# Two convolutions and a block filter on Trainium2: the data of x and h one column further in their buffers

## The chip, the cores and the metric

The kernel runs on one core of a Trainium2 chip. The metric is the device time of one launch in microseconds, the median over the runs. TensorE, VectorE, ScalarE, GpSimd and SyncE are PE, DVE, ACT, POOL and SP in the profile; PEld is TensorE's load of weights.

## What is computed

The input x has shape (16, 16, 512, 512) in fp32: 16 images of 16 channels. The first layer is two 3x3 convolutions with padding, a ReLU between them, and x added to the result. The second takes differences of neighbours in a row, quantizes those of the first image, fits each 8x8 block of 16 channels to two base channels, and adds the filtered differences back to the rows.

```python
out = _conv2d_same(x, w1, b1)
out = jax.nn.relu(out)
out = _conv2d_same(out, w2, b2)
x = out + x
...
xc = x - x_left
In_max = jnp.abs(xc).max()
x1 = part_quant1(xc, In_max, BIT, en=1)
...
return rr + x_left
```

`x_left` is the row shifted by one column, and `rr` comes from the first image alone.

## The kernel before, in words

The work goes in 584 steps: 8 pairs of images times 73 tiles of 7 rows. A step holds 8 rows of 16 channels on the 128 partitions and the two images side by side along them. Six rows lie on partitions 0 to 95, and the two outer rows on the last 32.

Each convolution of a step is 18 matmuls (`conv` in the tensor block, L781, L783 and L785). The vertical taps are inside the 128x128 weights, so only three horizontal taps are left, `k` = 0, 1, 2. For each of two images and each tap there are three matmuls: high weights on the high part of the data, high weights on the low part, low weights on the high part. High and low are the two halves of an fp32 number (fp32r and the rest). The moving operand of tap `k` is 512 columns of a buffer, from column `15 + i * PITCH + k`, where `i` is the image in the step and `PITCH` is 528 columns (2,112 bytes). The buffers `xh`, `xl` (two slots each) and `h` (four slots, each with a high and a low half) have rows of `TW` = 1,072 columns (4,288 bytes). Image `i`'s data stand in columns 16 + 528 i to 527 + 528 i, and zeros to their left and right, which give the padding.

Who writes these buffers: ScalarE converts x into `xh` (`high`, L665) and the ReLU of the first convolution into the high half of `h` (`relu`, L703). GpSimd subtracts for `xl` (`low`, L605), VectorE for the low half of `h` (`low`, L983). All four use the helper `data`. SyncE copies the outer rows of `h` from one slot to the next (`seams`, L448), columns 16 to the end. The edge columns are zeroed once, at L624. ScalarE also puts the bias and the carried rows into PSUM ahead of each convolution (`start1` L680 and, by halves, L674; `start2` L696). VectorE adds x to the result (`y_of`, L965), takes the differences (L973) and their maxima (L978), and does the filter's sums.

TensorE's order is fixed in the code: convolution 1 of step t, then convolution 2 of step t - 3, from t = 0 to 586. At the start, while the first x is on its way, TensorE runs matmuls on a tile of zeros: 4 into each half of PSUM, P1 and P2, taking turns (L796, L797), and `WARM` = 16 more (L799). ScalarE's first seed waits for `bits_set`, which these count up.

Of the kernel before, what the change touches and what calls it, by code (L numbers as in the profile page):

```python
# [5 lines left out]
F32 = mybir.dt.float32  # L6
# [174 lines left out]


SETS = [(1, "f", 0), (1, "n", 1), (1, "n", 0), (2, "f", 0), (2, "n", 0), (2, "n", 1), (1, "f", 1), (2, "f", 1)]
WARM = 16


HALVES = {(1, 1): 1, (1, 2): 2, (1, 3): 3, (2, N - 3): 4, (2, N - 2): 5, (2, N - 1): 6}
# [41 lines left out]
def main_stage(p, tag, flag):  # L229
# [134 lines left out]

    def data(t, slot):

        return t[:, slot, 16:TW].rearrange("p (i w) -> p i w", i=2)[:, :, 0:W]

    def bank(P, s):

# [230 lines left out]
    @block.gpsimd  # L601
    def _(pool):
        def low(s):
            pool.wait_ge(x_high, s + 1)
            nc.gpsimd.tensor_tensor(out=data(xl, s % 2), in0=xt[:, s % XR, :, :], in1=data(xh, s % 2).bitcast(F32),  # L605
                                    op=ALU.subtract).then_inc(x_split, 1)

        def result(u):
            i = u.s % OR
            pool.wait_ge(y_done, u.s + 1)  # L610
            pool.wait_ge(r_in[u.s % RR], 16 * result_rows(u))
            if stored_rows(u.s - OR, i):
                pool.wait_ge(stored[i], 16 * stored_rows(u.s - OR, i))
            r = rt[:, u.s % RR, :].rearrange("p (a w) -> p a w", a=1).broadcast_to([128, 2, W])
            nc.gpsimd.tensor_tensor(out=ot[:, i, :, :], in0=yt[:, u.s % YR, :, 0:W], in1=r, op=ALU.add  # L615
                                    ).then_inc(added, 1)

        with only_if(pool, flag):
            if flag is None:
                nc.gpsimd.memset(zero[:, :].bitcast(F32), 0.0).then_inc(zeroed, 1)  # L620
                nc.gpsimd.memset(p.keep[:, :], 1.0).then_inc(masks, 1)
            for t in (xh, xl, hh, hl):
                for at in range(0, TW, PITCH):
                    nc.gpsimd.memset(t[:, :, at:at + 16].bitcast(F32), 0.0)  # L624
            nc.gpsimd.memset(yt[:, :, :, 0:1], 0.0).then_inc(edges, 1)
            pool.wait_ge(edges, 1)
            low(0)
            nc.gpsimd.memset(rt[:, :, :], 0.0).then_inc(edges, 1)
            pool.wait_ge(edges, 2)
            for t in range(N + LAG + 1):  # L630
                if t + 1 < N:
                    low(t + 1)
                if chunk_at(t, 3) is not None:
                    k = chunk_at(t, 3)
                    pool.wait_ge(c_quant, k + 1)
                    if k:
                        pool.wait_ge(c_chosen, k)
                    nc.gpsimd.tensor_tensor(out=cp[:, 0, :, :], in0=cd[:, k % 2, :, :], in1=ca[:, 0, :, :], op=ALU.mult
                                            ).then_inc(c_prod, 1)
                    nc.gpsimd.tensor_tensor(out=cp[:, 1, :, :], in0=cd[:, k % 2, :, :], in1=ca[:, 1, :, :], op=ALU.mult  # L640
                                            ).then_inc(c_prod, 1)
                if chunk_at(t, 6) is not None:
                    k = chunk_at(t, 6)
                    pool.wait_ge(c_coeff, k + 1)
                    nc.gpsimd.tensor_tensor(out=pix(cp[:, 0]), in0=pix(ca[:, 0]), in1=wide(st[:, C1, :]), op=ALU.mult
                                            ).then_inc(c_term1, 1)
                    nc.gpsimd.tensor_tensor(out=pix(cp[:, 1]), in0=pix(ca[:, 1]), in1=wide(st[:, C2, :]), op=ALU.mult
                                            ).then_inc(c_term2, 1)
                u = t - LAG - 1
                if u >= HELD * TILES:  # L650
                    result(STEPS[u])
            pool.wait_ge(max_parts, 1)
            nc.gpsimd.partition_all_reduce(p.amax[:, :], part[:, 0:1], 128, bass.bass_isa.ReduceOp.max
                                           ).then_inc(max_done, 1)
            pool.wait_ge(max_done, 1)

    @block.scalar
    def _(act):
# [46 lines left out]
        with only_if(act, flag):  # L705
            if flag is None:
                of = p.b1.rearrange("(a c) -> a c", a=1)
                act.dma_start(p.bias1[:, 2:3], of.broadcast_to([8, C])).then_inc(bias1_in, 16)
                act.wait_ge(cleared, 1)
                load_taps(act, 1, 0, slice(1, None, 2))  # L710
                act.wait_ge(zeroed, 1)
                nc.scalar.activation(spark[:, :], zero[:, 0:1].bitcast(F32), ACT.Copy)
            act.wait_ge(edges, 1)
            high(0)
            if flag is None:
                act.wait_ge(bits_set, 8)
                act.wait_ge(bias1_in, 16)
            start1(STEPS[0])
            if flag is None:
                act.wait_ge(cleared, 2)  # L720
                load_taps(act, 1, 1, slice(4, None))
            for t in range(N + LAG):
                u = t - LAG
                if flag is None and u == 0:
                    act.wait_ge(bias2_set, 4)
                    act.wait_ge(bits_set, 8 + WARM)
                if 0 <= u < N:
                    start2(STEPS[u])
                if t + 1 < N:
                    high(t + 1)  # L730
                if stage_of(BASE_AT, t, 4) is not None:
                    j = BASE_AT[t - 4]
                    act.wait_ge(b_in, 32 * (j + 1))
                    act.wait_ge(scaled, 1)
                    nc.scalar.activation(db[:, :, :, :], db[:, :, :, :], ACT.Copy, bias=MAGIC, scale=inv
                                         ).then_inc(b_scaled, 1)
                    act.wait_ge(b_scaled, j + 1)
                    if j:
                        act.wait_ge(b_stored, 48 * j)
                    nc.scalar.activation(ab[:, :, :, :], db[:, :, :, :], ACT.Copy, bias=-MAGIC).then_inc(b_quant, 1)  # L740
                if chunk_at(t, 9) is not None:
                    k = chunk_at(t, 9)
                    act.wait_ge(c_err, k + 1)
                    nc.scalar.activation(cp[:, 1, :, :], cp[:, 1, :, :], ACT.Square).then_inc(c_err2, 1)
                if chunk_at(t, 10) is not None:
                    k = chunk_at(t, 10)
                    act.wait_ge(c_chosen, k + 1)
                    if k:
                        act.wait_ge(rr_stored, 16 * k)
                    nc.scalar.activation(cr[:, :, :], cd[:, k % 2, :, :], ACT.Copy, scale=lsb).then_inc(c_raw, 1)  # L750
                if chunk_at(t, 2) is not None:
                    k = chunk_at(t, 2)
                    act.wait_ge(c_in, 48 * (k + 1))
                    nc.scalar.activation(cd[:, k % 2, :, :], cd[:, k % 2, :, :], ACT.Copy, bias=MAGIC, scale=inv
                                         ).then_inc(c_scaled, 1)
                    act.wait_ge(c_scaled, k + 1)
                    nc.scalar.activation(cd[:, k % 2, :, :], cd[:, k % 2, :, :], ACT.Copy, bias=-MAGIC
                                         ).then_inc(c_quant, 1)
                if flag is None and t == 0:
                    act.wait_ge(bias1_set, 4)  # L760
                if t + 1 < N:
                    start1(STEPS[t + 1])
                if t < N:
                    relu(t)

    @block.tensor
    def _(pe):
        def conv(P, bank, slot, high, low, c, u, done, seeded):
# [4 lines left out]
            for i in range(2):  # L773
# [3 lines left out]
                    pe.wait_ge(seeded, u.s + 1)  # L777
                out = P[:, 2 * bank + i, :]
                for k in range(3):
                    at = 15 + i * PITCH + k  # L780
                    nc.tensor.matmul(out, wh[:, k, :], high[:, slot, at:at + W], start=False, stop=False,  # L781
                                     skip_group_check=True)
                    nc.tensor.matmul(out, wh[:, k, :], low[:, slot, at:at + W], start=False, stop=False,  # L783
# [8 lines left out]
        with only_if(pe, flag):  # L792
            if flag is None:
                pe.wait_ge(zeroed, 1)
                for i in range(4):
                    nc.tensor.matmul(P1[:, i, :], zero[:, 0:128], zero[:, :], start=True, stop=True).then_inc(bits_set, 1)  # L796
                    nc.tensor.matmul(P2[:, i, :], zero[:, 0:128], zero[:, :], start=True, stop=True).then_inc(bits_set, 1)  # L797
                for i in range(WARM):
                    nc.tensor.matmul(P2[0:INNER, i % 4, :], zero[:, 0:INNER], zero[:, :], start=True, stop=True  # L799
                                     ).then_inc(bits_set, 1)  # L800
            pe.wait_ge(edges, 1)
            for t in range(N + LAG):
                if t < N:
# [345 lines left out]
```

## Time and profile before

| | before |
|---|---|
| median of 3 runs | 4930.13 us (4929.83 to 4933.68) |
| the profiled execution's own time | 4928.53 us |
| its span | 4926.6 us |
| granted TensorE clock, mean | 0.998 |
| TensorE busy | 99% |
| VectorE busy | 87% |
| GpSimd busy | 59% |
| ScalarE busy | 53% |

The span runs from the first to the last instruction. Matmuls are pipelined: each is shown with a duration of some 390 ns and the next one starts before it ends, so the interval from start to start tells more than the duration does. The granted clock is a share of TensorE's full clock.

### The profile page before, as it was taken

Reading aid. Unit: us, or ns where it says so; the run is one execution under the profiler, and the core shown is the slowest. Engines: PE = TensorE matmul, PEld = TensorE weight load, DVE = VectorE, ACT = ScalarE, POOL = GpSimd, SP = SyncE. Lnnn points to the kernel's source line nnn. Section 1 sums busy time; section 2 is a strip of 40 time slices with the busy share of each in tenths; the row PEclk is TensorE's granted clock in tenths of the full one; section 3 lists DMA queues with packets and bytes.
Section 4 is the critical chain, followed back from the end, with each engine's and each line's share of the span. In section 5 each row is a group of like instructions: output and inputs, shape, how many; then the busy total and the mean of one; then the engine's idle time right before and its main releaser. Section 6 shows DMA issues by size and latency. Waiting matters only on the chain. (4 is left out here: it accounts for less than half of the span.)

```text
span 4926.6 us, 60692 instructions
## 1 busy us (share of the span) xinstructions
PE 4889.5 (99%) x21048; PEld 3957.3 (80%) x21048; DVE 4272.7 (87%) x3620; ACT 2634.8 (53%) x2488; POOL 2929.5 (59%) x1098
## 2 busy tenths in 40 slices
PE   8999999999999999999999999999999999999998
PEld 7888888888888888788888888888888888888886
DVE  5778888889888889999788888888888888888876
ACT  4555555555555555555555555555555555555553
POOL 2234444444444446777666766676667666766665
PEclk9999999999999999999999999999999999999999
DMA  5667776666666667777688888888888888888864
GB/s 124 173 171 189 187 178 160 166 163 168 158 166 162 166 156 179 186 192 186 188 256 254 262 260 261 259 255 260 260 261 255 260 260 260 255 260 260 261 172 132
DMA packets 666501, 1032.47 MB, mean 210 GB/s; under 512 B 198218, under 2 KB 263754, under 8 KB 666186
## 3 DMA queue, kind: packets, MB, share of 16 engines
q1 hardware_dynamic: 665218, 1028.41, 75.7%
q8 instruction: 171, 2.80, 0.2%
q14 instruction: 144, 1.18, 0.1%
q10 hardware_dynamic: 968, 0.08, 0.0%
HBM read 546.37 MB, written 403.88 MB: 193 GB/s over the span
## 5 line engine op out<-in xcount | busy, mean ns | idle before, releaser
L605 POOL TENSOR_TENSOR xl_a<-xt_a,xh_a 128x1024 fp32r<-128x1024 f32 x584 | 1425.2, 2440 | 1966.2 <-ACT xh_a L665 1958.6
L781 PE MATMUL P<-xh_a,w1hn 128*128 128x512 f32 x3456 | 1364.4, 395 | 5.4 <-POOL xl_a L605 5.4
L783 PE MATMUL P<-h_a,w2hn 128*128 128x512 f32 x3456 | 1363.9, 395 | 0.0
L783 PE MATMUL P<-xl_a,w1hn 128*128 128x512 f32 x3456 | 1361.7, 394 | 0.0
L781 PE MATMUL P<-h_a,w2hn 128*128 128x512 f32 x3456 | 1356.4, 392 | 5.0 <-issue 2.7
L785 PE MATMUL P<-h_a,w2ln 128*128 128x512 f32 x3456 | 1359.4, 393 | 0.0
L785 PE MATMUL P<-xh_a,w1ln 128*128 128x512 f32 x3456 | 1358.2, 393 | 0.0
L973 DVE TENSOR_TENSOR diff_a<-yt_a 128x1024 f32<-128x1024 f32 x584 | 1311.1, 2245 | 5.2
L696 ACT ACTIVATE P<-P,bias,keep 128x1024 f32<-128x1024 f32 x573 | 674.7, 1178 | 1149.9 <-PE P L785 1149.9
L680 ACT ACTIVATE P<-P,bias,keep 128x1024 f32<-128x1024 f32 x573 | 673.9, 1176 | 1054.4 <-PE P L785 1032.0
L615 POOL TENSOR_TENSOR ot_a<-yt_a,rt_a 128x1024 f32<-128x1024 f32 x365 | 1201.7, 3292 | 16.2 <-DVE yt_a L965 15.3
L965 DVE TENSOR_TENSOR yt_a<-P,xt_a 128x1024 f32<-128x1024 f32 x584 | 714.0, 1223 | 485.0 <-ACT P L696 334.6
L983 DVE SCALAR_TENSOR_TENSOR h_a<-P,h_a 128x1024 fp32r<-128x1024 f32 x584 | 710.8, 1217 | 107.8 <-ACT h_a L703 107.8
L781 PEld LDWEIGHTS P<-xh_a,w1hn 128*128 128x128 f32 x3456 | 650.8, 188 | 159.7 <-POOL xl_a L605 6.3
L781 PEld LDWEIGHTS P<-h_a,w2hn 128*128 128x128 f32 x3456 | 647.3, 187 | 160.2 <-issue 6.3
L785 PEld LDWEIGHTS P<-xh_a,w1ln 128*128 128x128 f32 x3456 | 651.3, 188 | 154.2
L783 PEld LDWEIGHTS P<-xl_a,w1hn 128*128 128x128 f32 x3456 | 649.5, 188 | 151.8
L785 PEld LDWEIGHTS P<-h_a,w2ln 128*128 128x128 f32 x3456 | 650.6, 188 | 149.8
L783 PEld LDWEIGHTS P<-h_a,w2hn 128*128 128x128 f32 x3456 | 648.1, 188 | 150.9
L978 DVE TENSOR_REDUCE maxes_a<-diff_a 128x1 f32<-128x1024 f32 x584 | 705.7, 1208 | 0.0
L665 ACT ACTIVATE xh_a<-xt_a 128x1024 fp32r<-128x1024 f32 x584 | 611.5, 1047 | 13.8 <-DMA xt_a<-in_x 13.8
L703 ACT ACTIVATE h_a<-P 128x1024 fp32r<-128x1024 f32 x584 | 594.0, 1017 | 2.9 <-PE P L785 2.9
(117 smaller groups left out, 1682.0 us busy)
## 6 DMA issues: line engine op xcount, KB each, us to landing
xt_a<-in_x SPq DMA_DIRECT2D x1168, 192.0 KB, 3.5
out<-ot_a SPq DMA_DIRECT2D x730, 192.0 KB, 2.7
fy_a<-y_scratch SPq DMA_DIRECT2D x96, 1024.0 KB, 6.6
out<-fy_a SPq DMA_DIRECT2D x96, 1024.0 KB, 6.5
y_scratch<-yt_a SPq DMA_DIRECT2D x438, 192.0 KB, 2.7
h_a<-h_a SPq DMA_DIRECT2D x576, 132.0 KB, 3.3
xt_a<-in_x SPq DMA_DIRECT2D x1168, 64.0 KB, 3.1
rt_a<-rr_scratch SPq DMA_DIRECT2D x365, 192.0 KB, 3.0
```

The source lines that it names most:

```text
L605: nc.gpsimd.tensor_tensor(out=data(xl, s % 2), in0=xt[:, s % XR, :, :], in1=data(xh, s % 2).bitcast(F32), op=ALU.subtract).then_inc(x_spli ...
L615: nc.gpsimd.tensor_tensor(out=ot[:, i, :, :], in0=yt[:, u.s % YR, :, 0:W], in1=r, op=ALU.add).then_inc(added, 1)
L665: nc.scalar.activation(data(xh, s % 2), xt[:, s % XR, :, :], ACT.Copy).then_inc(x_high, 1)
L680: nc.scalar.activation(bank(P1, u.s), bank(P1, u.s + 1), ACT.Identity, bias=p.bias1[:, kind:kind + 1], scale=0.0 if u.first else p.keep[:, ...
L696: nc.scalar.activation(bank(P2, u.s), bank(P2, u.s + 1), ACT.Identity, bias=p.bias2[:, kind:kind + 1], scale=0.0 if u.first else p.keep[:, ...
L781: nc.tensor.matmul(out, wh[:, k, :], high[:, slot, at:at + W], start=False, stop=False, skip_group_check=True)
L783: nc.tensor.matmul(out, wh[:, k, :], low[:, slot, at:at + W], start=False, stop=False, skip_group_check=True)
L785: last = nc.tensor.matmul(out, wl[:, k, :], high[:, slot, at:at + W], start=False, stop=(k == 2), skip_group_check=True)
L965: nc.vector.tensor_tensor(out=yt[:, i, :, 1:W + 1], in0=bank(P2, u.s), in1=xt[:, u.s % XR, :, :], op=ALU.add).then_inc(y_done, 1)
L973: nc.vector.tensor_tensor(out=diff[:, d, :, :], in0=yt[:, i, :, 1:W + 1], in1=yt[:, i, :, 0:W], op=ALU.subtract).then_inc(y_diff, 1)
L978: nc.vector.tensor_reduce(maxes[:, u.s:u.s + 1], diff[:, u.s % DR, :, :], op=ALU.max, axis=AX.XY, apply_absolute_value=True).then_inc(y_ma ...
L983: nc.vector.scalar_tensor_tensor(out=data(hl, s % HR), in0=bank(P1, s), scalar=0.0, in1=data(hh, s % HR).bitcast(F32), op0=ALU.max, op1=AL ...
```

## The change

All data of `xh`, `xl` and `h` stand one column further, and the streams of the taps begin at columns 16, 17 and 18 (plus 528 for the second image) in place of 15, 16 and 17. The zeroed edge is one column wider, 17 from each multiple of 528, or up to the row's end. Apart from that, the start-up matmuls differ: 4 on P1, then 28 of 508 columns on P2, of which 12 read the zeros from column 0, 8 from column 1 and 8 from column 3, then 4 of 512 columns on P2. ScalarE's first seed waits for a count of 4 in place of 8.

```diff
-WARM = 16
+WARM = 28
...
     def data(t, slot):
 
-        return t[:, slot, 16:TW].rearrange("p (i w) -> p i w", i=2)[:, :, 0:W]
+        return t[:, slot, 1:1 + 2 * PITCH].rearrange("p (i w) -> p i w", i=2)[:, :, 16:16 + W]
...
                 for at in range(0, TW, PITCH):
-                    nc.gpsimd.memset(t[:, :, at:at + 16].bitcast(F32), 0.0)
+                    nc.gpsimd.memset(t[:, :, at:min(at + 17, TW)].bitcast(F32), 0.0)
...
             if flag is None:
-                act.wait_ge(bits_set, 8)
+                act.wait_ge(bits_set, 4)
                 act.wait_ge(bias1_in, 16)
...
                 for k in range(3):
-                    at = 15 + i * PITCH + k
+                    at = 16 + i * PITCH + k
...
                     nc.tensor.matmul(P1[:, i, :], zero[:, 0:128], zero[:, :], start=True, stop=True).then_inc(bits_set, 1)
+                for at, count in ((0, 12), (1, 8), (3, 8)):
+                    for i in range(count):
+                        nc.tensor.matmul(P2[:, i % 4, 0:W - 4], zero[:, 0:128], zero[:, at:at + W - 4], start=True,
+                                         stop=True).then_inc(bits_set, 1)
+                for i in range(4):
                     nc.tensor.matmul(P2[:, i, :], zero[:, 0:128], zero[:, :], start=True, stop=True).then_inc(bits_set, 1)
-                for i in range(WARM):
-                    nc.tensor.matmul(P2[0:INNER, i % 4, :], zero[:, 0:INNER], zero[:, :], start=True, stop=True
-                                     ).then_inc(bits_set, 1)
```

TensorE's order at the very start of the program, the one place where its instructions move (`P` is PSUM, the rows with `xh_a` are the first convolution):

```order
@@ -1,12 +1,6 @@
 L766 UNCONDITIONAL_BRANCH
-L796 MATMUL P<-zero_a 128x512
-L797 MATMUL P<-zero_a 128x512
-L796 MATMUL P<-zero_a 128x512
-L797 MATMUL P<-zero_a 128x512
-L796 MATMUL P<-zero_a 128x512
-L797 MATMUL P<-zero_a 128x512
-L796 MATMUL P<-zero_a 128x512
-L797 MATMUL P<-zero_a 128x512
-L799 MATMUL P<-zero_a 96x512 x16
+L796 MATMUL P<-zero_a 128x512 x4
+L799 MATMUL P<-zero_a 128x508 x28
+L802 MATMUL P<-zero_a 128x512 x4
 L781 MATMUL P<-xh_a,w1hf 128x512
 L783 MATMUL P<-xl_a,w1hf 128x512
```

The matmuls on zeros become 36 in place of 24, the clearing of P2 moves behind the others, and everything from the first convolution on keeps its order.

GpSimd's fills of the edges, ahead of its first work on x:

```order
 L621 MEMSET keep 128x2
-L624 MEMSET xh_a 128x2x16 x3
-L624 MEMSET xl_a 128x2x16 x3
-L624 MEMSET h_a 128x4x16 x6
+L624 MEMSET xh_a 128x2x17 x2
+L624 MEMSET xh_a 128x2x16
+L624 MEMSET xl_a 128x2x17 x2
+L624 MEMSET xl_a 128x2x16
+L624 MEMSET h_a 128x4x17 x2
+L624 MEMSET h_a 128x4x16
+L624 MEMSET h_a 128x4x17 x2
+L624 MEMSET h_a 128x4x16
 L625 MEMSET yt_a 128x6
```

There are as many fills as before, two of each three one column wider.

## Rows read from the trace of the kernel before

**Rows 1.** The page: span, then busy time, share and instructions of two engines.
```profile
span 4926.6 us, 60692 instructions
...
PE 4889.5 (99%) x21048; PEld 3957.3 (80%) x21048; DVE 4272.7 (87%) x3620; ACT 2634.8 (53%) x2488; POOL 2929.5 (59%) x1098
```

**Rows 2.** Windows of the whole program, core 0; the columns are in the first line.
```profile
core 0: us, PE busy (x) PEld busy (x) DVE busy (x) ACT busy (x) POOL busy (x), PEclk, DMA share, GB/s
...
400.00:1800.00 1400.00, 1400.00 (x6037) 1134.16 (x6037) 1248.39 (x1440) 814.35 (x774) 629.34 (x258) 1.00 0.69 168
1850.00:2350.00 500.00, 497.16 (x2141) 401.69 (x2140) 474.64 (x489) 287.45 (x272) 381.71 (x148) 1.00 0.74 186
2400.00:4880.00 2480.00, 2480.00 (x10694) 2009.07 (x10693) 2161.07 (x1285) 1268.51 (x1188) 1720.78 (x595) 1.00 0.84 250
```

**Rows 3.** Timeline of PE, 2014 to 2023 us: first matmul of each tap.
```profile
2014.56 0.39 PE L781 MATMUL P<-h_a,w2hn 128*128 128x512 f32 x1
...
2015.24 0.39 PE L781 MATMUL P<-h_a,w2hn 128*128 128x512 f32 x1
...
2015.94 0.40 PE L781 MATMUL P<-h_a,w2hn 128*128 128x512 f32 x1
...
2016.65 0.40 PE L781 MATMUL P<-h_a,w2hn 128*128 128x512 f32 x1
...
2017.35 0.39 PE L781 MATMUL P<-h_a,w2hn 128*128 128x512 f32 x1
...
2018.05 0.39 PE L781 MATMUL P<-h_a,w2hn 128*128 128x512 f32 x1
...
2018.75 0.39 PE L781 MATMUL P<-xh_a,w1hn 128*128 128x512 f32 x1
...
2019.44 0.40 PE L781 MATMUL P<-xh_a,w1hn 128*128 128x512 f32 x1
...
2020.13 0.39 PE L781 MATMUL P<-xh_a,w1hn 128*128 128x512 f32 x1
...
2020.84 0.40 PE L781 MATMUL P<-xh_a,w1hn 128*128 128x512 f32 x1
...
2021.53 0.39 PE L781 MATMUL P<-xh_a,w1hn 128*128 128x512 f32 x1
...
2022.23 0.39 PE L781 MATMUL P<-xh_a,w1hn 128*128 128x512 f32 x1
...
2022.93 0.39 PE L781 MATMUL P<-h_a,w2hn 128*128 128x512 f32 x1
```

**Rows 4.** Timeline of PE, 6.2 to 8.6 us: the start-up matmuls on zeros.
```profile
5.86 2.93 PE L799 MATMUL P<-zero_a 128*96 128x512 f32 x12
```

**Rows 5.** Groups of instructions by line, the engines that write or read moved data.
```profile
L605 POOL TENSOR_TENSOR xl_a<-xt_a,xh_a 128x1024 fp32r<-128x1024 f32 x584 | 1425.2, 2440 | 1966.2 <-ACT xh_a L665 1958.6 <-issue 7.3
...
L965 DVE TENSOR_TENSOR yt_a<-P,xt_a 128x1024 f32<-128x1024 f32 x584 | 714.0, 1223 | 485.0 <-ACT P L696 334.6 <-issue 148.4 <-PE P L785 2.0
...
L983 DVE SCALAR_TENSOR_TENSOR h_a<-P,h_a 128x1024 fp32r<-128x1024 f32 x584 | 710.8, 1217 | 107.8 <-ACT h_a L703 107.8
...
L665 ACT ACTIVATE xh_a<-xt_a 128x1024 fp32r<-128x1024 f32 x584 | 611.5, 1047 | 13.8 <-DMA xt_a<-in_x 13.8
```

**Rows 6.** Waits: who waited for whom, us in total, times, longest.
```profile
PE P L781 <- POOL xl_a L605: 8.3, 3, 4.5
```

**Rows 7.** Timeline of PE and ACT: the start, and the last matmul.
```profile
4.88 4.14 PE L799 MATMUL P<-zero_a 128*96 128x512 f32 x16
...
11.93 0.47 PE L781 MATMUL P<-xh_a,w1hf 128*128 128x512 f32 x1 [2.91 <-POOL xl_a L605]
...
16.87 0.75 ACT L674 ACTIVATE P<-P,bias,keep 128x512 f32<-128x512 f32 x1 [4.48 <-DVE bias L1022]
...
17.77 0.47 PE L781 MATMUL P<-xh_a,w1hn 128*128 128x512 f32 x1
...
4905.61 0.40 PE L785 MATMUL P<-h_a,w2ln 128*128 128x512 f32 x1
```

## The prediction

> **What bounds the kernel now.** I read the page first. TensorE is busy for 99% of the span, VectorE for 87%, and ScalarE and GpSimd for little more than half of it [rows 1]. A busy TensorE is only an occupied one, so the second view is the table of windows. In the undisturbed stretches there are 6,037 matmuls in 1,400 us and 10,694 in 2,480 us, at a granted clock of 1.00 (the 2.4 GHz level), which is 231.9 ns from the start of one matmul to the start of the next in both [rows 2]. The waits say the same: TensorE waited three times for the low parts of x, 8.3 us in all [rows 6]. Between the first matmul of the convolutions at 11.93 us and the last at 4905.61 us [rows 7] lie 21,023 intervals of 232.8 ns on average. So the time is the number of matmuls times their interval, and nothing else that the change touches is near the path. One nanosecond per matmul is 21 us, 0.43% of the run; a change of 0.2%, about what a measurement of this kernel can tell from none, is 9.9 us or 0.47 ns per matmul.
>
> The third view is where the 231.9 ns come apart. Six matmuls share each tap's column range, three for each image. The starts of each tap's first matmul in one pair of convolutions [rows 3] give for taps 0, 1 and 2, added over four groups of three, 2.76, 2.79 and 2.82 us, or 230.0, 232.5 and 235.0 ns per matmul. The rows are rounded to 10 ns, so I took the same intervals over the whole run between the two matmuls of [rows 7], leaving out 34 above 300 ns: tap 0 **229.7**, tap 1 **231.0**, tap 2 **235.2 ns** (6,993 to 7,002 intervals each). The pattern repeats within about 1 ns from step to step. The matmuls on zeros at the start, whose operand begins at the first byte of its buffer, are a fourth case: 12 of them from 5.86 us take 2.93 us, and without the 0.39 us of the last one that is 11 intervals of 230.9 ns [rows 4].
>
> Rows and buffers are whole multiples of 64 bytes, so a stream's start can be counted in such a piece. Before, taps 0, 1, 2 begin at columns 15, 16, 17: bytes 60, 0 and 4, and 2,048 bytes further they end in a piece of which they use 15, 16 and 1 columns. Tap 2, with one column in its last piece, is the dear one.
>
> **The change part by part.** *The streams of the taps.* They move to bytes 0, 4 and 8 in all 21,024 matmuls, 7,008 per tap. If the interval goes with the byte, byte 0 stays at 231.0 and byte 4 at 235.2 ns, now on taps 0 and 1. Byte 60 at 229.7 is given up for byte 8, which the trace doesn't show. Its nearest rows are byte 4 (one column in the last piece) at 235.2 and byte 60 (15 columns there, or three if the piece has 16 bytes) at 229.7. With two columns there, byte 8 lies between them, and neither is clearly nearer: by address it is byte 4, by a small piece's filling it is as near to three as to one. I take the middle, 232.4 ns. A set of three then costs 231.0 + 235.2 + 232.4 = 698.6 in place of 695.9 ns, and 2.7 x 7,008 is **+19 us**. The ends are 0 us (byte 8 at 229.7) and +38.5 us (byte 8 at 235.2, 5.5 x 7,008). Nothing excludes a gain, since tap and byte are tied together in this trace; the second rival prices it.
>
> *The writers of those buffers.* ScalarE's conversion of x (1,047 ns), GpSimd's difference (2,440 ns) and VectorE's low part of h (1,217 ns) now write and read one column further [rows 5]. VectorE's sum into y already writes from column 1 of its buffer, and takes 1,223 ns, 6 more than the aligned write [rows 5]. I cost the shift at 0 to 6 ns each, 0 us on the path: TensorE never waited for them in the steady part. The thinnest cover is the window from 1,850 to 2,350 us, where VectorE is busy for 474.6 of 500 us [rows 2]; over its 60 steps 0.42 us each are free there, 70 times those 6 ns. If that cover were gone, TensorE would wait at the low part of x or of h, once per step. The seams' transfers move the same columns 16 to the end, at the same size.
>
> *The zeroed edges.* The twelve edge fills on GpSimd stay twelve, eight of them 17 columns wide in place of 16. They are done once, and TensorE's first convolution waits for the low part of x, which waits for ScalarE's conversion, long behind them. 0 us.
>
> *The start-up matmuls.* There are 36 in place of 24. Twelve more at 231 ns are 2.8 us, and TensorE stood idle for 2.91 us before its first convolution [rows 7]; they just fit. Filling the gap may keep the clock up: the first convolution took 17.77 - 11.93 = 5.84 us, where 18 x 0.232 would be 4.18. But these 1.7 us don't come back, because the second convolution also needs ScalarE's seed, which waited for the bias until 16.87 us and takes 0.75 us, to 17.62 [rows 7]. That is 0.15 us before the 17.77 at which TensorE went on. Term: 0 us, with -0.2 and +0.5 us (fillers that outlast the gap) as its ends. ScalarE's first seed now waits for four fillers and not for eight; it began behind its own conversion, after both.
>
> The sum is 4,928.5 (the profiled execution's own time) + 19 = 4,948 us. The median of the runs stands 1.6 us above that execution, so I say **4,949 us**.
>
> **A rule against the trace.** Tap 0 has a single column in its first 16 bytes, tap 2 one in its last, and only tap 2 is dear. The Trainium skill's page "SBUF — State Buffer", section "Specifications (TRN2)", says that lines have 16 bytes and that an access needs two hits or more in a line to run at full bandwidth. By that rule both taps should pay before, and only the middle one after, so the sum would be a gain, where mine is a loss. The trace agrees for tap 2 and not for tap 0.
>
> **The rivals.** *First: no change, the interval goes with the place of the tap.* The third tap may be dear for a reason other than its address, for instance because it is last before the output moves to another bank, or every stream off byte 0 may cost alike, whichever byte it is. Two of three are off it before and after. For it: all three matmuls of tap 2 are dearer in both convolutions, and the last convolution of the run, with little else running, shows a pattern of its own. Against it: nothing but the address is known to differ. Time 4,930 us, a chance of 0.34, which also holds byte 8 near its low end.
>
> *Second, on the other side: a lone column at either end costs, and fewer streams have one.* Streams that begin at an odd column (two of three before, one after) average (229.7 + 235.2)/2 = 232.4 ns against 231.0 for the even one. One stream fewer of that kind saves 1.4 x 7,008 = 10 us; if its price is what tap 2 shows over tap 1, 4.2 ns, it saves 29 us. It decides once the new tap 2 falls by more than the new tap 1 rises. Against it: tap 0 is odd and the cheapest of all, cheaper than zeros read from byte 0. I take the middle, 20 us: 4,910 us, a chance of 0.26. The skill's rule above leads here.
>
> *Third: the writers slow down.* It needs 0.42 us more per step on VectorE to show, a third of its 1,217 ns. Each 0.1 us per step beyond that would add some 6 us over those 60 steps. A chance of 0.02, counted with slower.
>
> **How the numbers follow.** Byte 8 dear enough for over 9.9 us (above 231.1 ns) has 0.38, and with the writers slower comes to 0.40. Its own range is 4,940 to 4,968. The rival without a change has 0.34 (within 0.2%) and the gain 0.26. The range of 8 in 10 reaches up to byte 8 at byte 4's price, 4,968, and down to a little past the middle of the gain, 4,908; the rest of the gain and a price above byte 4's are left out.
>
> **What the profile after would show.** Right: tap 0 near 231, tap 1 near 235, tap 2 at 232 or more, a mean interval of 232.9 ns, with 34 or so longer gaps as before. No change: the third tap stays near 235 and the first near 230. Gain: tap 2 falls to 231 or below while tap 1 stays under 235. The start-up matmuls at the clock's upper level also show the bytes, 12, 8 and 8 of them at bytes 0, 4 and 12. What would make me wrong altogether: idle time ahead of TensorE's matmuls in every step, or a mean interval that moves while all three taps move together.

## The result and the profile after

The changed kernel takes **4961.43 us** (median of 3 runs, 4960.68 to 4961.85), before took 4930.13 us. The ratio is 1.006, with a 95% interval of 1.0047 to 1.0074: slower by 31 us.

The page of the changed kernel, its span and busy times:

```profile
span 4959.6 us, 60716 instructions
...
PE 4923.3 (99%) x21060; PEld 3976.0 (80%) x21060; DVE 4141.6 (84%) x3620; ACT 2638.7 (53%) x2488; POOL 2663.5 (54%) x1098
```

The span has grown by 33.0 us, and TensorE is busy for 99% of it as before [rows 1]. VectorE fell from 4272.7 to 4141.6 us and GpSimd from 2929.5 to 2663.5 us: two engines off the path became quicker, and the kernel slower. The windows of the same undisturbed stretches, in the columns of [rows 2]:

```profile
400.00:1800.00 1400.00, 1400.00 (x5999) 1131.47 (x5998) 1203.48 (x1432) 809.97 (x769) 548.74 (x255) 1.00 0.69 167
...
2400.00:4880.00 2480.00, 2480.00 (x10626) 2004.36 (x10625) 2075.19 (x1278) 1262.30 (x1180) 1587.16 (x591) 1.00 0.84 249
```

In 1,400 us TensorE starts 5,999 matmuls where it started 6,037, and 10,626 in place of 10,694 in 2,480 us, at the same granted clock of 1.00. So in these stretches a matmul takes 233.4 ns from start to start, not 231.9, and TensorE is busy throughout. The timeline of TensorE for one pair of convolutions, the first matmul of each tap, in the manner of [rows 3]:

```profile
2014.84 0.39 PE L781 MATMUL P<-xh_a,w1hn 128*128 128x512 f32 x1
...
2015.53 0.39 PE L781 MATMUL P<-xh_a,w1hn 128*128 128x512 f32 x1
...
2016.24 0.39 PE L781 MATMUL P<-xh_a,w1hn 128*128 128x512 f32 x1
...
2016.93 0.40 PE L781 MATMUL P<-xh_a,w1hn 128*128 128x512 f32 x1
...
2017.63 0.40 PE L781 MATMUL P<-xh_a,w1hn 128*128 128x512 f32 x1
...
2018.34 0.39 PE L781 MATMUL P<-xh_a,w1hn 128*128 128x512 f32 x1
...
2019.04 0.40 PE L781 MATMUL P<-h_a,w2hn 128*128 128x512 f32 x1
...
2019.74 0.40 PE L781 MATMUL P<-h_a,w2hn 128*128 128x512 f32 x1
...
2020.44 0.39 PE L781 MATMUL P<-h_a,w2hn 128*128 128x512 f32 x1
...
2021.14 0.40 PE L781 MATMUL P<-h_a,w2hn 128*128 128x512 f32 x1
...
2021.85 0.40 PE L781 MATMUL P<-h_a,w2hn 128*128 128x512 f32 x1
...
2022.56 0.39 PE L781 MATMUL P<-h_a,w2hn 128*128 128x512 f32 x1
...
2023.24 0.39 PE L781 MATMUL P<-xh_a,w1hn 128*128 128x512 f32 x1
```

From each row to the next are three matmuls. Taps 0, 1, 2 take 2.80, 2.83 and 2.77 us for twelve, or 233.3, 235.8 and 230.8 ns each. The dear tap is now the middle one, the one at byte 4. Over the whole run, with the intervals above 300 ns left out:

```
ns from start to start      tap 0           tap 1           tap 2           mean
before                      229.7 (byte 60) 231.0 (byte 0)  235.2 (byte 4)  231.95
changed                     232.7 (byte 0)  236.0 (byte 4)  231.7 (byte 8)  233.43
```

1.48 ns times 20,990 intervals is 31.1 us, as much as the difference of the medians (31.3 us). The spans of the profiled executions differ by 33.0 us: 2.2 us more lie in the 33 or 34 pauses above 300 ns, and the first convolution starts 0.3 us earlier.

Each tap's figure is a mean over the twelve matmuls that it has in a pair of convolutions, and over all steps. The intervals form a pattern over the 36 matmuls of a pair of convolutions, and matmuls of the same byte differ in it: before, the twelve of byte 12 (in 16) average 227.9 to 233.3 ns each, those of byte 0 227.1 to 235.0, those of byte 4 230.9 to 239.9. This is no noise, for the same 36 averages come back within 0.15 ns in e5, and in the convolutions of e4 and e10. So a price by byte, here and below, is a mean and not what each matmul pays. The start of TensorE's program:

```profile
3.17 7.35 PE L799 MATMUL P<-zero_a 128*128 128x508 f32 x28
...
10.36 1.09 PE L802 MATMUL P<-zero_a 128*128 128x512 f32 x4
...
11.61 0.47 PE L781 MATMUL P<-xh_a,w1hf 128*128 128x512 f32 x1 [0.16 <-issue]
```

The matmuls on zeros fill the gap that stood there [rows 7], and the first convolution starts at 11.61 us in place of 11.93. The streams from column 1 and from column 3 of the zeros have rows of their own when the timeline is cut at their times (the first holds one matmul of the group ahead of it):

```profile
6.40 2.28 PE L799 MATMUL P<-zero_a 128*128 128x508 f32 x9
...
8.52 2.00 PE L799 MATMUL P<-zero_a 128*128 128x508 f32 x8
```

The second row is the eight from column 3, byte 12: without the last one's 0.39 us they take 1.61 us for seven intervals, 230 ns. The first has the last stream from byte 0 and the eight from byte 4: 1.89 us for eight intervals, 236 ns, of which the first is that of the stream from byte 0. The difference between the bytes is there when the convolutions have not begun.

### The profile page after: what moved, and what is told of

Same layout as the page of the kernel before. It is cut to its first block and busy times, and to the rows that moved or that the text cites. A ratio compares the mean times of both kernels' runs of the same rounds, so it can differ in the third digit from the quotient of the medians.

```text
span 4959.6 us, 60716 instructions
## 1 busy us (share of the span) xinstructions
PE 4923.3 (99%) x21060; PEld 3976.0 (80%) x21060; DVE 4141.6 (84%) x3620; ACT 2638.7 (53%) x2488; POOL 2663.5 (54%) x1098
## 5 line engine op out<-in xcount | busy, mean ns | idle before, releaser
L605 POOL TENSOR_TENSOR xl_a<-xt_a,xh_a 128x1024 fp32r<-128x1024 f32 x584 | 1169.9, 2003 | 2262.3 <-ACT xh_a L665 2254.9
L975 DVE TENSOR_TENSOR diff_a<-yt_a 128x1024 f32<-128x1024 f32 x584 | 1256.5, 2152 | 5.2
L985 DVE SCALAR_TENSOR_TENSOR h_a<-P,h_a 128x1024 fp32r<-128x1024 f32 x584 | 711.6, 1219 | 178.8 <-ACT h_a L703 178.8
L665 ACT ACTIVATE xh_a<-xt_a 128x1024 fp32r<-128x1024 f32 x584 | 614.6, 1052 | 15.0 <-DMA xt_a<-in_x 15.0
```

The lines of the kernel that those rows point to most:

```text
L665: nc.scalar.activation(data(xh, s % 2), xt[:, s % XR, :, :], ACT.Copy).then_inc(x_high, 1)
L975: nc.vector.tensor_tensor(out=diff[:, d, :, :], in0=yt[:, i, :, 1:W + 1], in1=yt[:, i, :, 0:W], op=ALU.subtract).then_inc(y_diff, 1)
L985: nc.vector.scalar_tensor_tensor(out=data(hl, s % HR), in0=bank(P1, s), scalar=0.0, in1=data(hh, s % HR).bitcast(F32), op0=ALU.max, op1=AL ...
```

## The experiments

All are edits of the kernel before. Wherever data move by s columns, the edit is that of the change with s for 1: the helper `data`, the zeroed edges 16 + s columns wide, and the taps from column 15 + s. The intervals given by tap come from the starts of all matmuls of a run, intervals above 300 ns left out. Bytes are counted in 16.

### e1 and e2: three columns and two

```diff
-        return t[:, slot, 16:TW].rearrange("p (i w) -> p i w", i=2)[:, :, 0:W]
+        return t[:, slot, 3:3 + 2 * PITCH].rearrange("p (i w) -> p i w", i=2)[:, :, 16:16 + W]
...
-                    nc.gpsimd.memset(t[:, :, at:at + 16].bitcast(F32), 0.0)
+                    nc.gpsimd.memset(t[:, :, at:min(at + 19, TW)].bitcast(F32), 0.0)
...
-                    at = 15 + i * PITCH + k
+                    at = 18 + i * PITCH + k
```

This is the edit of e1; e2 has 2, 18 and 17 in place of 3, 19 and 18.

> The kernel before with all data of xh, xl and h three columns further, so that taps 0, 1, 2 begin at bytes 8, 12, 0 of a 16-byte piece (8, 12, 16 of a 64-byte one); the start-up is that of before. Theory A (the price goes with the byte in 16; byte 4 is the dear one): no stream starts at byte 4, so the mean interval is about (231.7 + 229.7 + 231.8)/3 = 231.1 ns, 0.9 ns under before, 18 us faster: 4912 us. Theory B (the price goes with the tap's place or any stream off byte 0 costs alike): one stream in three on byte 0, as before, 4930 us. Theory C (a set pays for how many columns it is shifted against the writers or the seams): slower than the changed kernel, above 4961 us.

Measured: 4917.11 us against 4931.32 us of before on the same chip, ratio 0.9973 (0.9963 to 0.9983). The taps at bytes 8, 12, 0 take 231.7, 230.8 and 231.5 ns, 231.30 on average. This is the one arrangement without a stream at byte 4, and no tap is at 235. The windows of e1:

```profile
400.00:1800.00 1400.00, 1400.00 (x6055) 1140.02 (x6054) 1250.08 (x1442) 817.83 (x777) 630.03 (x259) 1.00 0.69 169
...
2400.00:4880.00 2480.00, 2480.00 (x10724) 2019.48 (x10723) 2163.70 (x1288) 1272.24 (x1191) 1720.68 (x595) 1.00 0.84 250
```

6,055 and 10,724 matmuls, 18 and 30 more than before in the same time [rows 2]. Theory B and C fall: place cannot explain it, since the third tap lost its 235 ns, and three columns of shift are not worse than one. The gain is 14 us, where the sum of single prices gave 18.

> The same with two columns: bytes 4, 8, 12, and no stream at byte 0. Theory A: (235.6 + 231.7 + 229.7)/3 = 232.3 ns, 0.4 ns over before, about 4938 us, with tap 0 as the dear one. Theory B (any stream off byte 0 costs alike): three of three are off it, dearer than both kernels, about 4960 to 4975 us. Theory C: between the changed kernel and e1.

Measured: 4949.05 us, ratio 1.0037 (1.0023 to 1.0052). Bytes 4, 8, 12 take 234.9, 233.4 and 230.6 ns, 232.96 on average. The dear one is the first tap, as theory A says, but theory A's time of 4938 us is missed by 11: byte 8 is 1.7 ns dearer here than on the changed kernel, and byte 12 0.9 ns dearer than byte 60 before. Theory B's 4960 or more isn't reached.

### e3 and e8: the same bytes in 16, others in 64

The same edit with 4 and with 15 columns.

> The same with four columns: bytes 12, 16, 20, that is the bytes 12, 0, 4 of before if a piece has 16 bytes, but 12, 16, 20 in place of 60, 0, 4 if it has 64. Theory A with 16-byte pieces: the time and the three intervals of before, 4930 us, tap 2 dear. Theory A with 64-byte pieces: other intervals, by more than 1 ns on some tap. Theory B: 4930 us.

Measured: 4936.83 us, ratio 1.0011 (1.0001 to 1.0021). Taps 230.4, 231.0 and 235.2 ns, mean 232.23. Two of three are those of before to 0.1 ns, the first is 0.7 ns dearer at byte 12 of 64 than at byte 60. That is 5 us, about what the time is above the 4930 us expected for 16-byte pieces; the 1 ns expected for pieces of 64 bytes is not reached either.

> The kernel before with all data fifteen columns further: taps 0, 1, 2 begin at bytes 56, 60, 0 of a 64-byte piece, the same as 8, 12, 0 of a 16-byte one, as in e1. If only the byte in 16 counts: e1's time, 4912 to 4922 us. If the place in 64 bytes counts as the zeros of e4 have it (233.4, 226.9 and 229.2 at columns 14, 15 and 16): 229.8 ns on average, 45 us faster than before, 4886 us.

Measured: 4919.11 us, ratio 0.9974 (0.9964 to 0.9984); the taps take 232.6, 230.5 and 231.1 ns, mean 231.39. This is e1's time, not 4886 us. Both say that in the kernel the byte in 16 sets most of a tap's mean, and that the place in 64 moves it by 1 ns at most. The low values that e4 has at columns 15 and 16 don't carry over.

### e4: streams of zeros from every column

```diff
+                for i, at in enumerate(SINGLE):
+                    nc.tensor.matmul(P2[:, i // 9 % 4, :], zero[:, 0:128], zero[:, at:at + W], start=True, stop=True
+                                     ).then_inc(bits_set, 1)
```

`SINGLE` holds each of the columns 0 to 16 and 32 twelve times; a like loop runs the sets of three taps.

> The kernel before with a longer start-up: on a tile of zeros 12 matmuls of 512 columns from each of the columns 0 to 16 and 32, then five sets in the order of the convolutions (three matmuls each from columns s, s+1, s+2, six times over, s = 15 to 19). Nothing else runs on TensorE, and hardly anything on the other engines. Theory A: by column, about 229 ns at columns 0, 4, 8, 16, 32, 8 ns more at 1, 5, 9, 13, and between them for the others; the sets then follow before, changed, e2, e1, e3 in the order of their means. Theory B: all of the columns 1 to 15 but the multiples of four alike, or all alike. Theory C (contention with the writers): no difference by column here. The span grows by some 110 us of start-up.

Measured: 5028.29 us in one run, the longer start-up included. The mean interval in ns, the first of each twelve left out:

```
byte in 16    columns and means
0             0: 228.9   4: 232.1   8: 233.5   12: 232.3   16: 229.2   32: 231.8
4             1: 236.5   5: 240.0   9: 234.7   13: 233.2
8             2: 233.2   6: 233.5   10: 233.9  14: 233.4
12            3: 228.9   7: 226.7   11: 229.8  15: 226.9
```

With nothing else on TensorE and hardly anything on the other engines, the bytes still differ, by 8 ns between the means of byte 12 (228.1) and byte 4 (236.1). That excludes theory B, and contention with the writers (theory C) as what makes the bytes differ. The full kernel agrees: in the trace of before, matmuls at the same one of the 36 positions take on average the same within 0.2 ns whether GpSimd or VectorE is at work beside them or not. Columns of the same byte spread, though: those of byte 0 from 228.9 to 233.5 ns, those of byte 4 from 233.2 to 240.0, so the bytes are apart in their means and not column by column. Byte 8 stands at 233.5, between its neighbours. Twelve matmuls of the very same stream don't take the same time: at column 4 the intervals go 227, 235, 235, 230 and again, at column 5 they stay at 240. So a mean over twelve is a mean over a small repeating pattern. The five sets of three taps came out at 235.2, 233.1, 233.0, 231.8 and 231.8 ns for s = 15 to 19. The order that theory A wanted isn't there: the set of before is the dearest of the five here, and in the kernel it is the second cheapest of them. Sets of zeros are no measure of the kernel below 3 ns.

### e5: the start-up alone

```diff
-WARM = 16
+WARM = 28
...
-                act.wait_ge(bits_set, 8)
+                act.wait_ge(bits_set, 4)
```

and the loops of the changed start-up, as in the change.

> The kernel before with the changed start-up alone (36 matmuls on zeros, ScalarE's first seed behind 4 of them), data and taps where they were. My theory: the start-up is worth nothing, within 1 us of before, 4930 us, the mean interval of the taps stays at 231.9 to 232.0 ns. Rival: the start-up carries part of the 31 us, because the convolutions fall into another repeating pattern after another beginning: over 4935 us with another mean interval.

Measured: 4931.98 us against 4931.31, ratio 0.9999 (0.9989 to 1.0008), mean interval 231.95 ns. The start-up is worth nothing that can be measured, and the three taps are at 229.7, 231.0 and 235.2 ns, those of before.

### e6 and e9: one convolution at a time

```diff
+        off = 1 if t is xh or t is xl else 0
+        return t[:, slot, off:off + 2 * PITCH].rearrange("p (i w) -> p i w", i=2)[:, :, 16:16 + W]
...
-                    at = 15 + i * PITCH + k
+                    at = (16 if c == 1 else 15) + i * PITCH + k
```

e9 is the reverse, with `h` moved and x's buffers where they were.

> The kernel before with only xh and xl moved by one column (convolution 1 alone), h where it was. My theory (the price is that of the stream read, matmul by matmul): convolution 1 takes the intervals of the changed kernel (233.8 ns on average) and convolution 2 keeps those of before (231.9), so the time is about 4930 + 1.8 x 10,512 ns = 4949 us. Rival (the two convolutions' patterns hang together, or the writes into h cost): convolution 2's intervals move as well by more than 0.5 ns, or the time is outside 4944 to 4953 us.

> The kernel before with only h moved by one column (convolution 2 alone), the complement of e6. If the two convolutions add up, e6 gave 6 us of the changed kernel's 31, so this one gives the other 25: 4955 to 4957 us. If each convolution pays for its own streams alone, by the changed kernel's intervals, 4930 + 1.2 x 10,512 ns = 4943 us, and convolution 1 stays at 231.98 ns. If the pattern carries over from one to the other, as e6 hints, convolution 1's interval moves by over 0.3 ns though its bytes stay.

Measured: e6 4936.99 us, ratio 1.0012 (1.0002 to 1.0021); e9 4951.03 us, ratio 1.0037 (1.0023 to 1.0051). The windows of e6, then of e9:

```profile
400.00:1800.00 1400.00, 1400.00 (x6025) 1134.29 (x6024) 1208.80 (x1439) 813.45 (x773) 551.87 (x257) 1.00 0.69 168
...
2400.00:4880.00 2480.00, 2480.00 (x10673) 2009.22 (x10672) 2078.40 (x1283) 1266.94 (x1186) 1593.41 (x593) 1.00 0.84 250
```

```profile
400.00:1800.00 1400.00, 1400.00 (x6014) 1132.84 (x6013) 1244.52 (x1436) 811.84 (x771) 622.93 (x255) 1.00 0.69 168
...
2400.00:4880.00 2480.00, 2480.00 (x10651) 2006.75 (x10650) 2157.38 (x1279) 1265.49 (x1184) 1712.69 (x592) 1.00 0.84 250
```

e6 starts 6,025 and 10,673 matmuls in these stretches, e9 6,014 and 10,651; by all intervals that is 232.41 and 232.87 ns. (The execution of e9 that was profiled took 4963.43 us, 12 us above its median, with 67 pauses above 300 ns in place of some 30; the intervals leave these out.)

```
ns, mean of the three taps     convolution 1    convolution 2
before                         231.98           231.92
e6, x moved                    233.52 (+1.5)    231.31 (-0.6)
e9, h moved                    232.45 (+0.5)    233.30 (+1.4)
changed, both moved            233.77 (+1.8)    233.09 (+1.2)
```

The convolution whose bytes move becomes dearer each time, by about what it shows in the changed kernel. But the other one moves too, though its bytes stay, and in e6 it becomes cheaper. Both my expectations that each pays for itself (4949 and 4943 us) are missed, and what the rival said of the other convolution's interval came about; the rival does not say how one convolution acts on the other, and no run shows it. In e6, fifteen of convolution 1's eighteen positions take what they take in the changed kernel within 0.1 ns, and only the first three, right behind convolution 2, differ. Together the two give 6 + 20 = 26 of the 31 us, so that e9's other expectation, 4955 to 4957 us by addition, is missed too.

### e7, e11 and e12: the order of the streams

```diff
-                for k in range(3):
+                for n, k in enumerate((2, 1, 0)):
```

e7 does this to before and e11 to e1, e12 puts the pass outside and the tap inside:

```diff
+                for n, (w, data_part) in enumerate(((wh, high), (wh, low), (wl, high))):
+                    for k in range(3):
+                        at = 15 + i * PITCH + k
+                        last = nc.tensor.matmul(out, w[:, k, :], data_part[:, slot, at:at + W], start=False,
+                                                stop=(n == 2 and k == 2), skip_group_check=True)
```

> The kernel before with the taps of each image in the order 2, 1, 0, so the streams begin at bytes 4, 0, 60 in this order; nothing else differs. Byte theory: the first three matmuls of each nine are now the dear ones (about 235), the last three the cheap ones (about 230), and the time stays within 0.2% of 4930 us. Place theory: the last three stay dear at about 235 whatever they read. Neighbour theory (a stream pays for what follows it): the mean interval moves by over 0.5 ns, over 10 us.

Measured: 4944.03 us, ratio 1.0027 (1.0017 to 1.0037). In order of time the bytes 4, 0, 12 take 236.1, 231.4 and 230.4 ns, mean 232.60. The dear stream goes with its byte to the first place, so the place theory is out. The mean rises by 0.65 ns although the three streams are the same, which is what the neighbour theory expected. The weights of the taps change their order along with the streams, and no run separates the two.

> e1 with the taps of each image in the order 2, 1, 0, so bytes 0, 12, 8 of 16. If only the bytes count, e1's time, 4917 us, within 5 us. If descending order costs by itself, as e7 (13 us over before) could be read, about 4930 us.

Measured: 4929.29 us, ratio 0.9996 (0.9986 to 1.0005). Bytes 0, 12, 8 take 231.0, 231.3 and 233.3 ns, mean 231.86, 0.56 above e1. So the reversed order costs 12 or 13 us in both kernels.

> The kernel before with the nine matmuls of an image in the order pass outside, tap inside: each stream's neighbours are now those of the other two taps, bytes 12, 0, 4, 12, 0, 4, and so on. If a stream pays for its own byte alone: 231.9 ns, 4930 us within 5, the third of each three dear at about 235. If what follows or precedes it counts, the mean moves by over 0.3 ns, over 6 us.

Measured: 4961.06 us, ratio 1.0066 (1.0049 to 1.0083). The windows of e12:

```profile
400.00:1800.00 1400.00, 1400.00 (x6002) 1130.20 (x6001) 1241.34 (x1434) 809.74 (x770) 624.50 (x255) 1.00 0.69 168
...
2400.00:4880.00 2480.00, 2480.00 (x10630) 2002.12 (x10629) 2156.91 (x1277) 1260.08 (x1181) 1710.97 (x591) 1.00 0.84 249
```

6,002 and 10,630 matmuls, nearly the counts of the changed kernel, with the very bytes of before. Bytes 12, 0, 4 take 233.4, 231.5 and 235.1 ns. Byte 4 costs what it costs before; byte 12 costs 3.7 ns more than before. Its place right behind byte 4 does not explain that: before, the four matmuls of byte 12 that stand right behind one of byte 4 average 230.2 ns, and the eight behind one of their own byte 229.4. As large as the change itself, this is an effect of order alone, but of which order is open, since the weights and the high and low parts of the data also take turns differently here.

### e10: other lengths and fewer weights

```diff
+PLAN = [(s, n, 128) for s in range(4) for n in (512, 510, 508, 506, 504)] + [(s, 512, m) for m in (64, 32) for s in range(4)]
...
+                for s, n, m in PLAN:
+                    for i in range(12):
+                        nc.tensor.matmul(P2[0:m, i % 4, 0:n], zero[:, 0:m], zero[:, s:s + n], start=True, stop=True
+                                         ).then_inc(bits_set, 1)
```

> The kernel before with a longer start-up on zeros: 12 matmuls each from the columns 0, 1, 2, 3 with lengths 512, 510, 508, 506 and 504, then 512 columns with 64 and with 32 weight columns. If the price is that of a lone column in the last piece of 16 bytes (my reason for tap 2), the dear ones are start 1 with 512, 508 and 504 and start 3 with 510 and 506, and start 1 with 510 and 506 is cheap. If it is that of the first piece's filling, start 1 is dear at every length, by about 5 to 8 ns over start 3. If the weights' loads collide with the stream, the differences by start shrink with 64 and 32 weight columns; if not, they stay.

Measured: 4989.56 us in one run. Mean intervals in ns (* marks a stream that ends with one column in its last 16 bytes; the first group ran while the clock rose and is left out):

```
start, byte    512     510     508     506     504     512, 64 weights   512, 32 weights
0, byte 0      -       226.8   228.4   228.7   228.3   230.3             231.6
1, byte 4      235.8*  233.5   236.3*  226.5   231.5*  234.7*            236.6*
2, byte 8      233.6   234.5   233.5   233.4   229.5   230.1             231.8
3, byte 12     228.9   230.1*  226.6   230.4*  226.7   228.8             228.5
```

On average, streams with a lone column at the end are 4.5 ns dearer at start 1 (234.5 with it, 230.0 without) and 2.9 ns at start 3 (230.3 and 227.4). With the same end, start 1 is still dearer than start 3, by 2.6 ns or more on average. That favours my reason for the dear tap in part, with a price at the end and one at the beginning, but does not show it: each is a mean of two or three lengths, 504 columns with a lone last one (231.5) are cheaper at start 1 than 510 without (233.5), and at start 2, where no stream ends with one column, the lengths differ by 5 ns as well. Byte 8 is dear with two columns at either end, and for that I have no reason. Fewer weight columns leave byte 4 and byte 12 where they were within about 1 ns, so the loads of weights don't cause the difference between those two; byte 8 falls by 2 to 3.5 ns. And 504 columns take no less than 510 (228.3 against 226.8 at start 0).

## Why the prediction held, and where it missed

**What bounds the kernel** held: TensorE has some 34 pauses above 300 ns before and after, and the time moved with the interval, 1.48 ns times the count, for all but 2 us.

**The interval goes with the byte** held in kind, for the means of a tap. The dear stream went from the third place to the middle with byte 4 (235.2 to 236.0 ns), to the first in e2 and e7, and away in e1 and e8. In the seven kernels that read byte 4 with one tap in both convolutions it lies between 234.9 and 236.1 ns, and no other byte's tap reaches that. For a single convolution this is less sharp: in e12 byte 12 takes 235.3 ns in convolution 1, and in e2 byte 4 takes 233.8.

**The size of the step missed.** I gave +2.7 ns to a set of three, all of it for byte 8 in place of byte 60, and kept byte 0 at 231.0 and byte 4 at 235.2. Measured are +2.0 ns for that exchange (231.7 against 229.7), +1.7 for byte 0 and +0.8 for byte 4. That is 14, 12 and 5 us, and the forecast of 19 us fell short by 12. Two misses of opposite sign stand behind this: the one term that was priced, byte 8, came out 5 us under its price, and the two that were put at nothing brought 17 us. The failed step is "byte 0 stays at 231.0 and byte 4 at 235.2 ns, now on taps 0 and 1". The signs named beforehand show the same: tap 2, which was to be at 232 ns or more, is at 231.7, and tap 0, which was to stay near 231, is at 232.7. So the forecast had the direction from the right mechanism, but that the size came out so near is in part luck: the priced term alone gives 14 of the 31 us. A stream's interval hangs on what stands around it too: in e12 the bytes of before in another order cost as much as the changed bytes in theirs, and in e6 and e9 a convolution moved whose bytes had not. The 31 us are thus shown as a sum over taps, but how much of byte 0's 12 us is due to its new neighbours and how much to the pattern as a whole stays open.

**The writers** held at 0 us on the path. ScalarE's conversion takes 1,052 ns against 1,047, and VectorE's write into h 1,219 against 1,217. GpSimd became quicker, which I had not thought of, below.

**The start-up** held at 0 us: e5.

**The rivals.** The first (the place of the tap, or all streams off byte 0 alike) is excluded by e1, e4 and e7. The second said that fewer streams with a lone column would be faster; the kernel got slower, in part because byte 8, which has two columns at each end, is dearer than byte 60, which has one at its beginning (231.7 against 229.7 ns). In e10 streams with a lone last column are 3 to 4.5 ns dearer on average, with single lengths that go against it. The Trainium skill's "SBUF — State Buffer", section "Specifications (TRN2)", wants two hits or more in each line of 16 bytes for full bandwidth. The measurements agree on average for the last line of a stream and not for the first, and byte 8 decides against it as the rule of this change. The third, slower writers, did not come.

**A faster version** than both is e1: three columns further and no stream at byte 4, 14 us under before (ratio 0.9973, 0.9963 to 0.9983). e8 gives 12 us.

## What to carry to other kernels

Where TensorE is bound by its streams of fp32r data, look at the interval from start to start for each operand address, not at the duration of a matmul: the streams of the three taps share their lines of the page, and differ by 5 ns of 230. Average over the whole repeating pattern, since single matmuls of one byte lie up to 9 ns apart. Before moving data, price every byte that a sliding tap will use, in the kernel itself, since the order of the streams counts as much as the byte (e12: 30 us with the bytes of before). If three neighbouring columns have to be read, the set that leaves out byte 4 of 16 was the cheapest here.

## What the runs showed beyond that

GpSimd's difference of 128x1024 elements goes with the byte as well, the other way round. The groups of the changed kernel:

```profile
L975 DVE TENSOR_TENSOR diff_a<-yt_a 128x1024 f32<-128x1024 f32 x584 | 1256.5, 2152 | 5.2
...
L605 POOL TENSOR_TENSOR xl_a<-xt_a,xh_a 128x1024 fp32r<-128x1024 f32 x584 | 1169.9, 2003 | 2262.3 <-ACT xh_a L665 2254.9 <-issue 7.3
...
L985 DVE SCALAR_TENSOR_TENSOR h_a<-P,h_a 128x1024 fp32r<-128x1024 f32 x584 | 711.6, 1219 | 178.8 <-ACT h_a L703 178.8
```

It takes 2,003 ns with the data of xh and xl at byte 4, against 2,440 at byte 0 [rows 5], and VectorE's differences take 2,152 ns in place of 2,245:

```profile
L973 DVE TENSOR_TENSOR diff_a<-yt_a 128x1024 f32<-128x1024 f32 x584 | 1311.1, 2245 | 5.2
```

Their buffers did not move. They are quick in just the runs in which GpSimd's difference is (2,145 to 2,152 ns in the changed kernel, e2 and e6, 2,237 to 2,269 in all the others); no run shows why. e6, with x's buffers alone moved, and then e9, with h's alone:

```profile
L606 POOL TENSOR_TENSOR xl_a<-xt_a,xh_a 128x1024 fp32r<-128x1024 f32 x584 | 1171.0, 2005 | 2235.5 <-ACT xh_a L667 2228.2 <-issue 7.2
```

```profile
L606 POOL TENSOR_TENSOR xl_a<-xt_a,xh_a 128x1024 fp32r<-128x1024 f32 x584 | 1424.1, 2439 | 1978.4 <-ACT xh_a L667 1970.9 <-issue 7.4
```

So it is xh's and xl's address that counts: 2,005 and 2,439 ns. Data at byte 8 (e2) take 2,001 ns; at byte 12 (e1, e8) 2,428 and 2,431 ns. In a kernel that GpSimd bounds, one column would be worth 18% of this instruction.

A stream's interval doesn't go with its length between 504 and 512 columns: at start 0 it is 228.3 ns for 504 columns and 226.8 for 510, at start 3 it is 226.7 for 504 and 226.6 for 508 (e10). The Trainium skill's "TensorE: Matmul & The Clock Gate", section "Back-to-back issue gap", gives the gap of an isolated matmul at the upper clock as N / 2.4 + 2.5 ns for N columns; six columns would be an estimated 2.5 ns more by it, and here they are 1.5 ns less. By the same formula 512 columns would take an estimated 215.8 ns; on zeros in e4 they take 226.7 to 240.0 ns by column.
